# The third mixture's tiles: where the next rows are turned

**Profile.** The page is one execution under the profiler, slowest core; times in us unless marked ns, Lnnn a source line. Parts: engine busy times, 40 slices in busy tenths (PEclk is TensorE's granted clock), DMA queues, the critical chain, the costliest instruction groups (busy, mean ns, idle before and its releaser), DMA issues. The chain is left out here.

```text
span 1709.2 us, 24812 instructions
## 1 busy us (share of the span) xinstructions
PE 1373.5 (80%) x8103; PEld 1014.9 (59%) x8103; DVE 861.2 (50%) x2064; ACT 677.5 (40%) x1655; POOL 214.8 (13%) x598
## 2 busy tenths in 40 slices
PE   6576779997886775666669999997289999999967
PEld 3354456775353762444448865554257878888756
DVE  5577745555667565799955421111333332332234
ACT  4577723332612324567633322211133333333323
POOL 0000000000035200000001200000213434333110
PEclk9889979997979787689888999999589999999988
DMA  8211102100000001211116401111500000000000
GB/s 282 87 55 54 37 27 88 61 27 1 0 1 0 1 0 49 84 45 47 47 66 265 186 16 31 31 35 34 194 1 1 1 1 1 0 0 1 1 1 25
DMA packets 36704, 80.55 MB, mean 47 GB/s; under 512 B 4617, under 2 KB 17673, under 8 KB 35089
## 3 DMA queue, kind: packets, MB, share of 16 engines
q1 hardware_dynamic: 35088, 75.33, 12.6%
q0 software_dynamic: 1536, 4.20, 0.7%
HBM read 64.02 MB, written 15.50 MB: 47 GB/s over the span
## 5 line engine op out<-in xcount | busy, mean ns | idle before, releaser
L357 PE MATMUL bank<-ident,layer_attention_work 128*128 128x128 f32 x640 | 143.9, 330 | 88.1 <-DVE layer_attention_work L476 81.9
L357 PEld LDWEIGHTS bank<-ident,layer_attention_work 128*128 128x128 f32 x640 | 80.2, 160 | 151.1 <-ACT layer_attention_work L420 72.8
L430 ACT ACTIVATE layer_attention_work<-bank 128x128 f16<-128x128 f32 (+3 forms) x256 | 111.8, 437 | 90.9 <-PE bank L367 89.8
L470 DVE TENSOR_REDUCE layer_attention_work<-bank 128x1 f32<-128x128 f32 (+3 forms) x256 | 125.2, 489 | 43.0 <-PE bank L350 37.6
L420 ACT ACTIVATE layer_attention_work<-bank,layer_attention_work 128x128 f32<-128x128 f32 (+3 forms) x256 | 134.2, 524 | 21.9 <-DVE layer_attention_work L470 21.4
L2483 PEld LDWEIGHTS bank<-layer_attention_kv,layer_attention_probs 128*128 128x128 f32 x1024 | 133.2, 191 | 16.1 <-issue 5.2
L2532 ACT ACTIVATE layer_attention_probs<-bank 128x512 f32<-128x512 f32 x128 | 76.4, 597 | 159.0 <-PE bank L2472 156.4
L2483 PE MATMUL bank<-layer_attention_kv,layer_attention_probs 128*128 128x129 f32 x1024 | 135.6, 276 | 1.9 <-DVE layer_attention_o_tok L2589 1.6
L2472 PE MATMUL bank<-layer_attention_qT,layer_attention_kT 128*128 128x512 f32 x384 | 129.7, 446 | 1.4 <-DVE layer_attention_kT L2575 1.4
L476 DVE TENSOR_TENSOR layer_attention_work<-bank,layer_attention_work 128x128 f16<-128x128 f32 (+3 forms) x256 | 123.6, 483 | 5.5 <-ACT layer_attention_work L430 3.7
L347 PE MATMUL bank<-layer_attention_big 128*128 128x128 bf16 (+3 forms) x256 | 85.0, 333 | 38.2 <-DMA layer_attention_big<-qk_parts 37.9
(11 more groups left out here) (358 smaller groups left out, 2639.6 us busy)
## 6 DMA issues: line engine op xcount, KB each, us to landing
layer_experts_experts<-in_l_routed SPq DMA_DIRECT2D x8, 1920.0 KB, 10.9
layer_attention_big<-qk_parts SPq DMA_DIRECT2D x128, 96.0 KB
qk_parts<-layer_attention_big SPq DMA_DIRECT2D x8, 768.0 KB, 7.6
layer_attention_big<-qk_parts SPq DMA_DIRECT2D x64, 64.0 KB
layer_experts_combine_b<-combine_weights SPq DMA_DIRECT2D x8, 512.0 KB, 4.3
layer_experts_ring<-in_l_shared SPq DMA_DIRECT2D x10, 384.0 KB, 4.2
sorted_rows<-zerob SPq DMA_DIRECT2D x1, 2944.0 KB, 13.8
layer_experts_rows<-sorted_rows SPq DMA_DIRECT2D x23, 128.0 KB, 2.2
```

Source lines behind the costliest of these rows:

```text
L357: last = pe.transpose(T_BANKS[k % 2][:, m * P:(m + 1) * P], probs[:, k % 2, m * P:(m + 1) * P], c.ident)
L430: act.activation(hi[:, k % 2, 0:n], T_BANKS[k % 2][:, 0:n], ACT.Copy)\
L470: dve.tensor_reduce(negmax[:, at], S, AX.X, ALU.max, negate=True)\
```

**Old kernel.**

| what | before |
|---|---|
| median of 3 runs | 1712.88 us (1712.6 to 1718.73) |
| the profiled execution | 1710.94 us, span 1709.2 us |
| the mixture's stretch 996 to 1190 us: TensorE busy | 177.95 us of 194 |
| its granted TensorE clock | 1.00 in each part of that stretch |
| the same stretch: VectorE, ScalarE busy | 36.35 us, 39.32 us |
| a tile's load of rows, issue to landing (median) | 2.2 us |

**Reference program.**

```python
logits = jnp.einsum('th,eh->te', xt, w_router)
scores = jax.nn.sigmoid(logits)
topk_w, topk_i = jax.lax.top_k(scores, TOPK)          # TOPK = 2
topk_w = topk_w / jnp.sum(topk_w, axis=-1, keepdims=True)
...
gate = jax.nn.silu(jnp.einsum('th,eih->tei', xt, wg))  # i = 640, h = 256
up = jnp.einsum('th,eih->tei', xt, wu)
expert_out = jnp.einsum('tei,ehi->teh', gate * up, wd)
out = jnp.einsum('te,teh->th', comb, expert_out)
...
out = out + jnp.einsum('tji,jhi->th', sgate * sup, sd)
```

**Change tried.** On TensorE, the row transposes of tile j+2 come ahead of the down product of tile j in place of behind it. On ScalarE, the copy of those turned rows comes ahead of the copy of the result of tile j. The row transposes of tile j+2 get a wait for both copies of the turned hidden values of tile j, the same count that the down product of tile j waits for.

```diff
@@ turn_rows
                 pe.wait_ge(rows_loaded[j % 2], 16 * (j // 2) + 16)
                 if j >= 1:
                     pe.wait_ge(s["rows_ready"], j)
+                if j >= 2:
+                    pe.wait_ge(s["hiddenT_ready"], 2 * (j - 2) + 2)
                 for k in range(DC):
                     last = pe.transpose(TX[:, k * P:(k + 1) * P], rows[:, j % 2, k * P:(k + 1) * P], c.ident)
                 last.then_inc(s["rows_turned"], 1)
@@ the loop on TensorE
                 turn_hidden(j)
                 if j + 1 < NJ:
                     second(j + 1, coming)
-                routed_down(j, held)
                 if j + 2 < NJ:
                     turn_rows(j + 2)
+                routed_down(j, held)
                 held = coming
@@ the loop on ScalarE
                 last_hidden(j)
                 if j + 1 < NJ:
                     gates(j + 1)
-                copy_y(j)
                 if j + 2 < NJ:
                     ready_rows(j + 2)
+                copy_y(j)
```

**Estimate beforehand.** TensorE was taken to bound the 23 routed tiles, busy 178 of 194 us. 21 holes times 0.61 us, less about 0.07 us a tile, gave 21 times 0.54 us, 11.3 us: 1701.5 us, range 1698.5 to 1709 us.

**Outcome.** The edit saved 1.2% of the run time.

The changed kernel takes 1695.29 us (median of 6 runs, 1686.26 to 1700.83) against 1712.8 us before (6 runs): a ratio of 0.9884, 95% interval 0.9861 to 0.9906, that is 16 to 24 us less (the two medians as they stand are 17.5 us apart).

A forecast was written before the change was run, and what follows sets the result against it.

The forecast's parts named there:

- 21 of 23 holes close: Waits ahead of the gate product: all but the first two tiles' close, 21 times 0.61 us, 12.8 us.
- no new wait arises at the transposes' new place: Transposes, 0.38 us, at the down product's old start wait for the same hidden-value copies, the longer ended at 1065.35.
- the rows' load and the late copy of the result have slack: Load issued at 1060.36 lands in 2.2 us, ahead of 1065.5; result copy needed only more than 3.69 us later.
- the price of a hole: Each closed wait ahead of the gate product saves 0.61 us, less about 0.07 us: 0.54 us a tile.
- The deduction for the register read: About 0.07 us a tile off, above all for the next expert's read having to fit behind the down product's end.
- strongest counter-case: Register read and first weight load take nearly all 0.61 us, transposes add about 0.1 us: near 1715 us; no own chance.

**Why the forecast had the direction and missed the size.**

The main cause of the gain is that TensorE no longer stops once per tile ahead of the gate product; such a stop is called a hole here. Before, it turned the next rows behind the down product and then had to wait for ScalarE to copy them out before the gate product could start. Turned and copied ahead of the down product, the rows are ready 1.6 us early. The loop over 23 tiles fell from 192.0 to 172.4 us, by 19.6 us or 0.93 us for each of the 21 tiles concerned, and the whole kernel from 1712.8 to 1695.29 us. Loop lengths and starts here are read from one profiled execution of each kernel.

**The mechanism was right.** The forecast said that 21 of 23 holes close, that no new wait arises at the transposes' new place, and that the rows' load and the late copy of the result have slack. All three held. The waits for the turned rows fell from 23, 14.1 us in sum, to 2, 1.1 us in sum. The transposes start 0.14 us after VectorE's copy that they wait for (1065.76 to 1065.90), as the down product did before in the same place (1065.35 to 1065.50). No wait for the result's copy appears in the loop on TensorE. The slack of the load did shrink: issued at 1061.86 and landing in 2.2 us (median), it is there 1.8 us ahead of the transposes, against 5.2 us before (1060.36, then 2.2 us, to 1067.75). One load in the loop took 4.0 us to land and used that up; its step took 7.46 us in place of 7.42. The idle time of TensorE in the loop fell by 12.8 us, which is the forecast's 21 times 0.61 us.

**The step that failed is the price of a hole.** The forecast took 0.61 us, the idle time in the gate product's row, less 0.07 us. Closing a hole was worth 0.95 us: the step between gate products fell from 8.37 to 7.42 us (a few steps of the changed kernel are longer, so the loop gives 0.93 us a tile). The missing 0.34 us lie in rows that count as busy, and differences of starts show them. From the transposes' start to the next start took 1.00 us before (1067.75 to 1068.75) and takes 0.25 us now (1065.90 to 1066.15): beside the 0.61 us of idle time, 0.14 us of the transposes' own end, which counted as busy, no longer stand alone. From the gate product's start to the hidden transposes took 3.54 us and takes 3.43 us, since its first load of weights now runs under the end of the down product. The down product's ten matmuls took 2.25 us and take 2.16 us to the next start, because its first load of weights now runs under the transposes ahead of it, which take over the wait for the hidden values. 0.61, 0.14, 0.11 and 0.09 make 0.95 us. With the 0.07 us that was taken off without cause, the forecast was 0.41 us a tile short.

A kernel that puts a bare stop back shows this with no other engine in the wait. With TensorE waiting only for its own down product ahead of each gate product, the loop is 10.9 us longer than in the changed kernel, 0.52 us a stop, of which 0.26 us is shown as idle and the rest as busy. In a step of it where 0.25 us is idle, the end of the down product adds 0.16 us (2.57 against 2.16 us to the next start, less the idle time) and the gate product's first load of weights 0.10 us (3.53 against 3.43 us). So this kernel bears out the 0.14 and the 0.11 us as costs of the stop. The 0.09 us is not one of them: it came with the transposes' new place. With TensorE's order alone, where the hole is still open, the copy of the result starts 2.36 us after the down product's start (1065.03 to 1067.39) against 2.45 before (1065.50 to 1067.95).

By the same measure one stop is left in each step. The four matmuls behind the hidden transposes (1064.87) take 1.03 us to the next start, though the down product's ten, each as long in the profile (0.38 us), take 2.16 us, which makes 0.86 us for four. The 0.17 us of difference is the wait for VectorE's copy of the hidden values, after whose end the next start comes. It stood there before the change too (1.04 us), the rows show next to none of it as idle time of the matmuls, and closing it was not tried.

The Trainium skill says in "Perfetto Trace Analysis", section "Tensor Engine Instruction (MATMUL, LD_WEIGHTS)", that the profiler estimates a matmul's end from its size, and that TensorE's queue can pull a weight load ahead of matmuls in flight. The traces agree: the same 664 matmuls at the same clock count for 177.5 busy us before and 170.75 after, and the gate product's weights load 0.21 us ahead of its first matmul only where there is no stop.

**The deduction for the register read was wrong.** The forecast took 0.07 us off for what the hole hid, above all the read of the next expert's number, without a row for it, and gave as its strongest counter-case that this read takes most of the 0.61 us. The hole never hid the read: in the kernel before, the read began at 1066.2 us, during the down product, and the hole ran from 1068.13 to 1068.75. The read does cost about 0.6 us where it is exposed. Moved ahead of the down product in the changed kernel, behind only two transposes, it lengthened the loop by 13.2 us, 0.63 us a tile; during the ten matmuls of the down product it costs nothing visible. The Trainium skill's "Advanced Engine Details and Errata", section "Sequencer Loop", has the sequencer push engine instructions into a queue and start control instructions itself. The traces agree: with the read moved, the down product's first register step comes only 0.6 us after the read's start (1070.3 to 1070.9), and where the ten matmuls were queued ahead of it they ran on during the read.

**Both halves of the change are needed.** With TensorE's order alone the loop is 3.4 us longer than before (195.4 us; the kernel 1717.84 against 1714.6 us), because the copy of the turned rows still stands behind the copy of the result, which waits for the down product. With ScalarE's order alone it is 1.2 us shorter (190.8 us; 1710.36 against 1714.6 us, a ratio of 0.9981 whose interval, 0.9959 to 1.0003, includes no change), because the copy still waits for transposes that come last.

The total was forecast as 1701.5 us. With the loop's measured 0.93 us in place of 0.54 us a tile the same sum gives 1712.9 less 19.6, 1693.3 us, within 2 us of the measured median: the loop alone accounts for the measured gain of 16 to 24 us.

**What to carry to other kernels.**

Price a hole on TensorE by the difference of starts, with and without it, not by the idle time in its row: the end of the last product and the first load of weights behind a wait are counted as busy, and here the difference came to half as much again as the idle time. To close a hole made by a trip over another engine, move the producer and that engine's copy together ahead of independent work; either one alone changed the loop by +3.4 or -1.2 us here, against -19.6 us for both. Keep register reads on TensorE behind a run of queued matmuls, here ten. After such a move look again at what fed the moved step: the load of the rows lost 3.4 of its 5.2 us of slack.

**What was not expected.**

A wait of TensorE for its own down product, put into the changed kernel, costs 0.52 us of a 7.94 us step although the row shows 0.25 to 0.35 us. A register read that was invisible during the down product cost 0.63 us a tile ahead of it.

The stage behind the mixture starts after over 30 us in which TensorE runs no matmul, and its clock rises at different moments in the profiled executions. The windows below run from the last transposes of the normalised x on. Each gives the stretch and its length in us, the busy time of TensorE's matmuls, TensorE's weight loads, VectorE, ScalarE and GpSimd with the number of instructions, then the granted clock, the DMA share and GB/s. Before:

```profile
1228.60:1235.00 6.40, 4.57 (x19) 3.60 (x17) 0.00 (x0) 1.75 (x7) 0.00 (x0) 0.50 0.69 292
1235.00:1240.00 5.00, 3.68 (x16) 3.45 (x17) 0.00 (x0) 0.99 (x6) 0.00 (x0) 0.50 0.01 3
```

After:

```profile
1208.40:1215.00 6.60, 3.83 (x26) 2.92 (x25) 0.00 (x0) 2.47 (x10) 0.00 (x0) 0.93 0.65 276
1215.00:1220.00 5.00, 4.61 (x17) 2.71 (x18) 0.69 (x1) 1.49 (x7) 0.00 (x0) 1.00 0.02 3
```

With ScalarE's order alone:

```profile
1234.50:1241.00 6.50, 3.70 (x27) 2.95 (x25) 0.00 (x0) 2.63 (x10) 0.00 (x0) 1.00 0.68 290
```

The granted clock is 0.50 (1.2 GHz) in both windows of the profile before; in the one after it is 0.93 as the mean of the first, most of it at 2.4 GHz, and 1.00 (2.4 GHz) in the second, in the same work. From those transposes to the first turned queries it is 25.1 us before (1228.6 to 1253.7) and 19.6 us after (1208.4 to 1228.0). It is 19.5 us with ScalarE's order alone (1234.5 to 1254.0), whose loop is nearly as slow as before, and 25.1 us with TensorE's order alone (1238.6 to 1263.7). So these 5 us of the 24.7 us between the two profiled spans (1709.2 and 1684.5 us) do not follow the length of the loop, and they are not credited to the change. Each kernel was profiled once, and what decides the moment in a given execution was not tried.
